# A graph network kernel: order of VectorE's step in the edge loop, and a rearranged prologue

**Profile.** The page is one execution under the profiler, slowest core; times in us unless marked ns, Lnnn a source line. Parts: engine busy times, 40 slices in busy tenths (PEclk is TensorE's granted clock), DMA queues, the critical chain, the costliest instruction groups (busy, mean ns, idle before and its releaser), DMA issues.

```text
span 7091.4 us, 181713 instructions
## 1 busy us (share of the span) xinstructions
PE 6983.4 (98%) x53960; PEld 6425.2 (91%) x53960; DVE 6722.1 (95%) x10317; ACT 5403.2 (76%) x15726; POOL 5272.4 (74%) x5527
## 2 busy tenths in 40 slices
PE   7999999999999999999999999999999999999999
PEld 6999999999999899999999999989999999999998
DVE  8999999999999899999999999989999999999998
ACT  7777777777777677777777777767777777777776
POOL 5777777777777677777777777767777777777775
PEclk9999999999999999999999999999999999999999
DMA  2221111111121122222221112111112221112111
GB/s 66 32 32 32 32 32 32 32 33 32 32 32 32 31 32 32 32 32 32 33 32 32 32 32 32 32 30 32 32 32 32 32 33 32 32 32 32 32 32 31
DMA packets 620032, 232.56 MB, mean 33 GB/s; under 512 B 431106, under 2 KB 619055, under 8 KB 619732
## 3 DMA queue, kind: packets, MB, share of 16 engines
q1 hardware_dynamic: 444596, 186.77, 10.2%
q0 software_dynamic: 175392, 45.25, 9.7%
HBM read 225.53 MB, written 5.94 MB: 33 GB/s over the span
## 4 chain that ended last, share of the span: by engine, by line
PE 81%; DVE 12%; issue 4%; DVEq 2%; DMA 0%; ACT 0%; POOL 0%; POOLq 0%; ACTq 0%
PE ps_p L545 68%; PE ps_g L574 9%; DVE picked L956 4%; PE ps_g L592 2%; DVE zxs L979 2%; DVE zxs L983 2%; DVE hots_b L897 2%; DVEq L1004 1%; PE ps_g L590 1%; DVE masks L950 0%; DVE place_hot L1000 0%; DVE x_all L1024 0%; PE ps_p L665 0%; PE ps_p L667 0%; PE ps_p L597 0%
## 5 line engine op out<-in xcount | busy, mean ns | idle before, releaser
L449 POOL DMA_INDIRECT zxs<-h_table,src_s x5481 | 5216.4, 952 | 1730.3 <-issue 1680.7
L545 PE MATMUL ps_p<-h_split,hots_a 125*128 125x400 f32 x18792 | 3621.1, 348 | 13.3 <-ACT hots_a L713 12.5
L545 PEld LDWEIGHTS ps_p<-h_split,hots_a 125*128 125x128 f32 x18792 | 3380.9, 188 | 15.2 <-issue 6.9
L545 PE MATMUL ps_p<-h_split,hots_b 125*128 125x400 f32 x12528 | 2491.8, 351 | 0.0
L545 PEld LDWEIGHTS ps_p<-h_split,hots_b 125*128 125x128 f32 x12528 | 2230.9, 188 | 175.9 <-issue 175.0
L713 ACT ACTIVATE hots_a<-fars 125x1536 fp32r<-125x1536 f32 x783 | 1165.0, 1488 | 1567.7 <-PE ps_p L545 1567.6
L721 ACT ACTIVATE onehot<-iota,fact_s 128x32 f32<-128x32 f32 x9396 | 2069.6, 309 | 3.7 <-DMA fact_s<-x_all 3.7
L956 DVE TENSOR_TENSOR picked<-ps_p,masks 128x1200 f32<-128x1200 f32 (+1 forms) x1566 | 1870.2, 1194 | 44.0 <-issue 10.2
L704 ACT ACTIVATE fars<-code_s,rowpart_neg 125x384 f32<-125x384 f16 x3132 | 1663.0, 604 | 17.1 <-DMA code_s<-code_table 16.8
L983 DVE TENSOR_TENSOR zxs<-ps_g,zxs 128x1536 f32<-128x1536 f32 x783 | 1376.4, 1758 | 104.5 <-DMA zxs<-h_table,src_s 7.6
L970 DVE TENSOR_REDUCE zxs<-picked 128x48 f32<-128x1200 f32 x783 | 1098.8, 1403 | 80.8
(11 more groups left out here) (117 smaller groups left out, 913.0 us busy)
## 6 DMA issues: line engine op xcount, KB each, us to landing
code_s<-code_table SPq DMA_DIRECT2D x783, 156.2 KB
zxs<-h_table,src_s POOLq DMA_INDIRECT x5481
attr_s<-in_edge_attr SPq DMA_DIRECT2D x783, 48.0 KB
src_s<-in_src SPq DMA_DIRECT2D x783, 6.0 KB
fact_s<-facts_table SPq DMA_DIRECT2D x780, 9.0 KB
facts_table<-x_all SPq DMA_DIRECT2D x1, 2349.0 KB, 7.6
g_sum<-in_dst SPq DMA_DIRECT2D x1, 1566.0 KB, 6.8
h_table<-zxs SPq DMA_DIRECT2D x12, 125.0 KB
```

What stands on the lines that cost most here:

```text
L449: pool.indirect_dma_start(out=to, out_offset=None, in_=h_table, in_offset=bass.IndirectOffsetOnAxis(ap=rows[:, t:t + 1], axis=0)).then_inc ...
L545: last = mm(ps_p[:, bank, 0:PART * D], hot[:, m, k * P:(k + 1) * P], h_split[:, h, m, :], start=(m == 0 and h == 0), stop=(m == PARTS - 1 ...
```

**Old kernel.**

| | before |
|---|---|
| time, median of 3 runs | 7094.94 us (7093.32 to 7096.8) |
| the profiled execution: time / span | 7093.21 us / 7091.4 us |
| TensorE matmul busy | 6983.4 us (98%) |
| VectorE busy | 6722.1 us (95%) |
| ScalarE busy | 5403.2 us (76%) |
| GpSimd busy | 5272.4 us (74%) |
| chain that ended last | PE 81%, DVE 12%, issue 4%, DVE's sequencer 2% |
| mean granted TensorE clock | 0.996 |

**Reference program.**

```python
# x (12500, 16), src/dst (400000,) with dst sorted, edge_attr (400000, 8); 3 layers
def _nnconv(x, src, dst, edge_attr, ew, eb, rw, rb):
    W = (edge_attr @ ew + eb).reshape(edge_attr.shape[0], x.shape[1], rw.shape[1])
    xj = x[src]
    msg = jnp.einsum('ei,eio->eo', xj, W)
    agg = jax.ops.segment_sum(msg, dst, num_segments=x.shape[0])
    return agg + x @ rw + rb
...
h = jnp.maximum(_layernorm(x, axis=-1), 0.0)
for i in range(N_LAYERS - 1):
    h = _nnconv(h, src, dst, edge_attr, edge_w[i], edge_b[i], root_w[i], root_b[i])
    h = _batchnorm(h, bn_gamma[i], bn_beta[i])
    h = jax.nn.relu(h)
h = _nnconv(h, src, dst, edge_attr, edge_w[-1], edge_b[-1], root_w[-1], root_b[-1])
h = jax.nn.relu(h)
return x + (h @ pred_w + pred_b)
```

**Change tried.** In VectorE's step `hot_b_step` comes in front of `add_step` and `x_add_step`. `x_add_step` reads each of its three places from `base_i` right in front of its addition, where it read all three ahead of its waits; after the last round they are still read ahead.

In the prologue, transfers whose number of rows isn't a multiple of 16 are cut in two (125 rows into 112 and 13, 87 into 80 and 7). The cast of `dst` to float goes from VectorE to ScalarE. The lowest and highest of three neighbours are found by two pairwise operations each instead of one reduction each. The 18 reductions of the transposed ends become 6, over up to four blocks each, with the PSUM banks laid out for it. PSUM is zeroed once, and ScalarE's copies of the turned rows take all groups in one instruction (7 instead of 25). In layer 0, ScalarE's `far_step` and `hot_a_step` of chunk 1 come in front of `dist_step` of chunk 0.

```diff
+        even = lambda n: (slice(0, n - n % 16), slice(n - n % 16, n))
+        EVEN_ROWS, EVEN_BLOCK = even(ROWS), even(CBLOCK)
+        def ends_bank(m, k):
+            bank, at = (2 * m + k // 4, k % 4) if k < EB - 1 else (BANKS - 1, m)
+            return ps_p[:, bank, at * P:(at + 1) * P]
...
-            sp.dma_start(x_early, rows_of(x)).then_inc(s_x, 16)
+            for part in EVEN_ROWS:
+                sp.dma_start(x_early[part], rows_of(x)[part]).then_inc(s_x, 16)
...
-            sp.dma_start(rows_of(h_table), h_rows).then_inc(s_table, 16)
+            for part in EVEN_ROWS:
+                sp.dma_start(rows_of(h_table)[part], h_rows[part]).then_inc(s_table, 16)
...
+            act.wait_ge(s_dst, 16)
+            copy(facts[:, :, REL], dst_i).then_inc(s_prep, 1)
...
-                for g in groups(q):
-                    part = slice(g * GW, g * GW + D)
-                    last = copy(turn_nodes(q)[part].rearrange("q (p k) -> q k p", k=BCOLS),
-                                ps_g[part, q % SLOTS, 0:NB].rearrange("q (k p) -> q k p", k=BCOLS))
-                last.then_inc(s_turned, 1)
+                copy(turn_nodes(q).rearrange("q (p k) -> q k p", k=BCOLS),
+                     ps_g[0:rows(q), q % SLOTS, 0:NB].rearrange("q (k p) -> q k p", k=BCOLS)).then_inc(s_turned, 1)
...
+                    far_step(0, 1, True)
+                    hot_a_step(0, 1, True)
                     dist_step(0, 0, True)
                     onehot_step(0, 0)
-                    far_step(0, 1, True)
                 edge_step(0, 0, True)
-                hot_a_step(0, 1, True)
+                if layer > 0:
+                    hot_a_step(0, 1, True)
...
+            v.memset(ps_g[:, :, 0:NB], 0.0).then_inc(s_blank, 1)
+            dve.wait_ge(s_x, 32)
...
-            v.tensor_copy(rel, dst_i).then_inc(s_prep, 1)
             dve.wait_ge(s_prep, 1)
-            for m, op in enumerate((ALU.min, ALU.max)):
-                v.tensor_reduce(chunk_ends[m].rearrange("p (c g) -> p c g", g=GROUPS), per_run, AX.X, op) \
-                    .then_inc(s_prep, 1)
+            for t in range(1, PER_G):
+                if t > 1:
+                    dve.wait_ge(s_ends, t - 1)
+                for m, op in enumerate((ALU.min, ALU.max)):
+                    ends = chunk_ends[m].rearrange("p (c g) -> p c g", g=GROUPS)
+                    last = v.tensor_tensor(ends, per_run[:, :, :, 0] if t == 1 else ends, per_run[:, :, :, t], op)
...
-                def x_add_step(r, first):
-
-                    bases = [base_of(r * SLOTS + i) for i in range(SLOTS)]
-                    dve.wait_ge(s_agg, (r + 1) * SLOTS + done)
-                    if not first:
-                        dve.wait_ge(s_xadd, r + 1 + layer * ROUNDS)
+                def x_add_step(r, bases):
+
                     for i in range(SLOTS):
-                        at = x_all[i * GW:i * GW + D, bass.ds(bases[i], CW)]
+                        base = bases[i] if bases else base_of(r * SLOTS + i)
+                        if i == 0:
+                            dve.wait_ge(s_agg, (r + 1) * SLOTS + done)
+                            dve.wait_ge(s_xadd, r + 1 + layer * ROUNDS)
+                        at = x_all[i * GW:i * GW + D, bass.ds(base, CW)]
                         last = v.tensor_tensor(at, at, ps_g[i * GW:i * GW + D, SLOTS - 1, G_X], ALU.add)
                     last.then_inc(s_xadd, 1)
...
+                    if later := ahead(r, j, last, 2):
+                        hot_b_step(*later, first and j + 2 < SLOTS, layer)
                     if j:
                         add_step(r, j - 1, first)
                     elif not first:
                         add_step(r - 1, SLOTS - 1, False)
-                        x_add_step(r - 1, False)
-                    if later := ahead(r, j, last, 2):
-                        hot_b_step(*later, first and j + 2 < SLOTS, layer)
+                        x_add_step(r - 1, None)
```

More of the change, by code:

```diff
@@ L208, in gnn @@
         s_zero, s_start, s_half = sem("s_zero"), sem("s_start"), sem("s_half")
+        s_ends, s_blank = sem("s_ends"), sem("s_blank")
         w_src, w_attr, w_fact, w_gath, w_rows = (sem("w_src"), sem("w_attr"), sem("w_fact"), sem("w_gath"),
@@ L257, in tables @@
         def tables(layer):
-            return 16 * (1 + layer * TURNS)
+            return 16 * (2 + layer * TURNS)
         def splits(layer):
@@ L265, in gnn @@
         BEHIND = 2
-        def ends_bank(n):
-            return ps_p[:, n // 4, n % 4 * P:(n % 4 + 1) * P]
+        even = lambda n: (slice(0, n - n % 16), slice(n - n % 16, n))
[3 more added lines that the diff above has]
+            return ps_p[:, bank, at * P:(at + 1) * P]
         def further_count(engine_type):
@@ L332, in load_codes @@
                   .then_inc(s_codes[j], 16)
-            sp.dma_start(x_early, rows_of(x)).then_inc(s_x, 16)
+            for part in EVEN_ROWS:
+                sp.dma_start(x_early[part], rows_of(x)[part]).then_inc(s_x, 16)
             for j in range(SLOTS):
                 load_src(one(j), j)
-            sp.wait_ge(s_x, 16)
+            sp.wait_ge(s_x, 32)
             sp.dma_start(dst_i, dst).then_inc(s_dst, 16)
-            sp.dma_start(src_i.rearrange("b (c e) -> b c e", c=CROWS),
-                         src_rows.rearrange("(b c) e -> b c e", c=CROWS)).then_inc(s_rowsrc, 16)
+            for part in EVEN_BLOCK:
+                sp.dma_start(src_i.rearrange("b (c e) -> b c e", c=CROWS)[part],
+                             src_rows.rearrange("(b c) e -> b c e", c=CROWS)[part]).then_inc(s_rowsrc, 16)
             sp.dma_start(cols_i, src_cols).then_inc(s_rowsrc, 16)
@@ L509, in _ @@
             pe.wait_ge(s_const, 6)
+            pe.wait_ge(s_blank, 1)
             pe.wait_ge(s_rows, 1)
@@ L525, in _ @@
                 m, k = n // EB, n % EB
-                last = nc.tensor.transpose(ends_bank(n)[0:BLOCK, :], chunk_ends[m][:, k * BLOCK:(k + 1) * BLOCK],
+                last = nc.tensor.transpose(ends_bank(m, k)[0:BLOCK, :], chunk_ends[m][:, k * BLOCK:(k + 1) * BLOCK],
                                            ident[:])
@@ L532, in _ @@
             for n in range(2 * EB):
-                last = mm(ends_bank(n)[:, 0:BLOCK], ones[0:BLOCK, :], ends_diag[:, n, :], start=True, stop=True)
+                last = mm(ends_bank(n // EB, n % EB)[:, 0:BLOCK], ones[0:BLOCK, :], ends_diag[:, n, :], start=True, stop=True)
             last.then_inc(s_ends_b, 1)
@@ L817, in _ @@
             dve.sem_inc(s_xadd, 1)
-            dve.wait_ge(s_x, 16)
+            v.memset(ps_g[:, :, 0:NB], 0.0).then_inc(s_blank, 1)
+            dve.wait_ge(s_x, 32)
             wide = lambda t: t[:].unsqueeze(2).to_broadcast([ROWS, COLS, D])
@@ L837, in _ @@
             v.tensor_scalar(h_rows, h_rows, 0.0, None, ALU.max).then_inc(s_rows, 1)
-            dve.wait_ge(s_dst, 16)
             rel = facts[:, :, REL]
-            v.tensor_copy(rel, dst_i).then_inc(s_prep, 1)
             dve.wait_ge(s_prep, 1)
             per_run = rel.rearrange("p c (g t) -> p c g t", t=PER_G)
-            for m, op in enumerate((ALU.min, ALU.max)):
-                v.tensor_reduce(chunk_ends[m].rearrange("p (c g) -> p c g", g=GROUPS), per_run, AX.X, op) \
-                    .then_inc(s_prep, 1)
+            for t in range(1, PER_G):
[4 more added lines that the diff above has]
+                    last = v.tensor_tensor(ends, per_run[:, :, :, 0] if t == 1 else ends, per_run[:, :, :, t], op)
+                    if t == PER_G - 1:
+                        last.then_inc(s_prep, 1)
+                if t < PER_G - 1:
+                    last.then_inc(s_ends, 1)
             by_part = (1.0 / PART, -(PART - 1) / (2.0 * PART), ALU.mult, ALU.add)
-            dve.wait_ge(s_rowsrc, 32)
+            dve.wait_ge(s_rowsrc, 48)
             v.tensor_scalar(code_f, src_i, *by_part).then_inc(s_code_steps, 1)
@@ L855, in _ @@
             for m, op in enumerate((ALU.min, ALU.max)):
-                for n in range(m * EB, (m + 1) * EB):
-                    last = v.tensor_reduce(ends_col[:, n:n + 1], ends_bank(n)[0:BLOCK, :], AX.X, op)
+                for k in range(0, EB, 4):
+                    n, many = m * EB + k, min(4, EB - k)
+                    of = ps_p[0:BLOCK, 2 * m + k // 4, :].rearrange("b (n e) -> b n e", e=P) if many == 4 \
+                        else ends_bank(m, k)[0:BLOCK].unsqueeze(1)
+                    last = v.tensor_reduce(ends_col[:, n:n + many], of, AX.X, op)
                 last.then_inc(s_prep, 1)
@@ L904, in _ @@
             ends_flat = ends_row.rearrange("p m r -> p (m r)")
[L905 to L908, removed]
+            for m in range(2):
+                for k in range(0, EB, 4):
+                    n, many = m * EB + k, min(4, EB - k)
+                    of = ps_p[:, 2 * m + k // 4, :].rearrange("p (q c) -> p q c", c=P) if many == 4 \
+                        else ends_bank(m, k).unsqueeze(1)
```

(7 more changed lines are left out.)

**Predicted.** The prediction took TensorE to bound most rounds of the edge loop, with VectorE a close second. From 7095 us it took 12 us for the loop and 10 us for the prologue, giving 7073 us, range 7056 to 7090 us.

**Outcome.** Change in run time: -0.72%.

The changed kernel takes 7045.25 us (median of 4 runs, 7036.4 to 7052.35) against 7095.87 us before (4 runs, 7093.32 to 7098.57): a ratio of 0.9928, 95% interval 0.9911 to 0.9945. That is 50.6 us, where 22 were forecast; 7045 lies under the range of 7056 to 7090.

The account below looks back on a forecast made before the run.

Parts of the forecast that it names:

- What bounds the loop: Edge loop: TensorE bounds most rounds, busy 98% of the span; VectorE is the close second, GpSimd third.
- The gain of the reordering on VectorE (0.2 to 0.5 us a round): Round's first step: place loads run while four comparisons keep VectorE busy, 0.2 to 0.5 us less in each of 261 rounds.
- Little of that moves the end, at most the 30.5 us; I count 12: Edge loop: only TensorE's stalls behind VectorE's product come back, at most 30.5 us; 12 us counted.
- GpSimd's pace would hold back part of it: Edge loop: GpSimd, with 6897 us of gathers and issue, holds back part of the gain; no separate size given.
- The prologue, 10 us: Prologue, on the chain: cast, reductions and input save some 8 us; with merged reductions and ScalarE's earlier one-hot, 10 us.
- The cast: Prologue: the cast of 3.33 us leaves VectorE, counted as 3.3 us.
- The input: Prologue: the input's 8.36 us should fall to about 6 us when spread evenly, counted as 2.4 us.
- The pairwise minimum and maximum: Prologue: two reductions of 6.75 us become four operations of about 4.6 us, counted as 2.1 us.
- the other two edits: Prologue: merged reductions and ScalarE's earlier one-hot bring the prologue's gain from some 8 us to 10 us.
- The way to a slower kernel, 7163 us: Round's first step: place loads before their additions not hidden, 0.3 us more in 261 rounds, 78 us; slower had chance 0.11.

**Why the time fell further than forecast.**

**The main cause: VectorE, which waits for no other engine in the loop, bounds it, and its round is shorter by 0.11 us.** A round's first step reads four places from `base_i` with register loads of 0.30 us each, which VectorE's sequencer makes while the product runs. Before, the first addition to `x_all` was issued behind all four and started 0.35 us after the addition in front of it; it now starts 0.20 us after it, and the step takes 4.09 instead of 4.33 us from the product to the masks. When only the loop was changed the kernel took 7046 us, against 7096 before. That it is VectorE's length, and not something about the loads, was shown by putting time back: the kernel with the new prologue and each place loaded at its addition, but the comparisons behind, took 7030 us; with one small spare VectorE operation in each of its rounds, 0.15 us more, it took 7062 us, with two, 0.42 us more, 7130 us.

**What bounds the loop: wrong.** The forecast took TensorE for the bound, from its 98% busy share, and VectorE for a close second. A busy TensorE was no proof: with two spare VectorE operations its busy time in the page is 6983.4 us, the same as before the change, while the kernel is 0.59% slower. The chain that ended last was no proof either: it is TensorE's for 94% in the changed kernel and for 97% in the kernel of 7030 us, whose time rose one for one with VectorE's work. What tells is that VectorE doesn't wait: in 6350 us of the loop, before the change as after it, its longest pause is 0.134 us. What it lacks to 100% there are short gaps between operations that depend on each other (over the whole kernel before, 104.5 us before 783 products and 80.8 us before 783 reductions, 0.13 and 0.10 us each).

**The gain of the reordering on VectorE (0.2 to 0.5 us a round): the mechanism is there, its size smaller.** The last two of the four loads do run under the comparisons now, but before, three had ended under the product already; 0.15 us of waiting was exposed, and loading each place at its addition removes the same 0.15 us without the reordering. The first step lost 0.24 us, the other two steps grew by 0.06 us each, and 0.11 us were left in the profiled execution, below the range. What else moved is the length of the four comparisons: from the first one's start to the next operation they take 1.13 us in the first step instead of 1.21, and 1.14 instead of 1.09 in the others. Slow are those in which one of GpSimd's gathers ends: 774 of them take 364 ns to the next start in the changed kernel and the other 2342 take 263 ns; before it was 335 and 265 ns. With only the loading of the places changed it was 312 and 264 ns, 41 us less over the kernel than with the whole change. That the comparisons now stand where they meet the gathers worse was not foreseen, and why they slow down was not tried.

**"Little of that moves the end, at most the 30.5 us; I count 12": the step that failed.** The loop's edits were worth 38 us on top of the new prologue (7083.66 against 7045.25 us), three times the count, and 49 us by themselves, although VectorE gained less than forecast: the two errors ran against each other. What moved the end was all of VectorE's gain, 0.11 us times 261 rounds, 29 us in the profiled executions. The cap was no cap. It took TensorE's idle time that ended with VectorE's product for all that VectorE costs. With the new prologue alone the page puts only 9.4 us down to that wait, and the loop's edits still took off 38. With only the loading of the places changed, the span went down by 54 us beyond the prologue's 10, while TensorE's whole idle time before its sums fell by 33 us, from 41.0 to 7.7. The rest is hidden in what the page calls busy: TensorE's busy time went down from 6983.4 to 6964.2 us, 19 us, with the same instructions.

**GpSimd's pace would hold back part of it: not seen.** In the 6350 us of the loop looked at VectorE waited for no gather, and the loading of the places alone gave 53 us (7083.66 to 7030.21), while gathers and issue between them took 6897 us before, 6866 after the change and 6884 in that kernel. What GpSimd does cost is the slower comparisons above. Whether its pace would stop a further gain was not tried.

**The prologue, 10 us: right in its sum, by terms that were partly others.** The prologue alone gave 12 us (7083.66 against 7095.59 us), and the trace has 10.2. The cast left the chain as forecast, 3.3 us; ScalarE does it in 2.85 us beside the layer norm. The input came 2.5 us earlier, 2.4 were forecast. The pairwise minimum and maximum gained nothing: 6.74 us from start to end of the four operations, 4.6 were forecast, and 6.74 before; this term was mis-sized by its whole 2.1 us. In its place came the transposes, which had no term and took 2.18 instead of 3.62 us. Of the 2 us left for the other two edits, the merged reductions gave 0.8 (2.88 instead of 3.65 us), and ScalarE's one-hot for chunk 1, made earlier, let TensorE's second group of picks start 9.9 us earlier, where VectorE's masks were 8.1 us earlier.

**The way to a slower kernel, 7163 us: didn't come.** It had the three loads exposed between the additions. They are not, not even with the comparisons behind them: two of them run while the product and the one-hot behind it are still busy, the last beside the first addition, and with the comparisons left behind the additions the kernel took 7030 us. The whole change is thus not the best of its parts: putting the comparisons in front as well cost 15 us.

**What to carry to other kernels.**

- Two engines that are both busy nearly all the time can't be told apart by their shares, nor here by the chain that ended last. Look for the longest pause of each over many rounds: VectorE's was 0.134 us in 6350 us. Then put a small spare operation into that engine: if the time rises with it, that engine is the bound, and every issue gap on it counts.
- A wait shown before the other engine is no cap on what comes back: 30.5 us were shown, and 38 to 49 us came back.
- Load a register where its first user stands, not a group of them ahead of all users, when the sequencer can run ahead under a long instruction; two edits that remove the same delay don't add up.
- Moving an operation changes what runs beside it. The comparisons lost in two steps of each round half of what the first step had won.

**What the runs showed of the hardware.**

A register load from `base_i` by VectorE's sequencer takes 305 ns in the median of the 1566 in the kernel before (297 to 552 ns). With the register instructions between them four take 1.8 us from the first one's start to the last one's end (4005.55 to 4007.35), just more than fits under a product of 1.76 us: three ended under it.

Comparisons (`TENSOR_SCALAR`, 125x256) slow down when a gather of GpSimd ends inside them. In the changed kernel, behind the prologue, 473 of 774 such comparisons last over 400 ns and none of the other 2342 does. The one-hot of the place shows it too: 235 of 427 with a gather's end inside last over 400 ns, none of the other 354, though the next operation starts 0.19 us after its start either way. The additions to `g_sum` and `x_all` and the masks show no such difference (239 additions to `x_all` with a gather's end inside: 278 ns, the other 544: 279 ns).

Pairwise operations on every third element gave nothing over a reduction: four of them with 1044 results each took 6.74 us from start to end, 1.69 us each, and two reductions of 3132 elements to 1044 took 6.74 us too, 3.37 us each.

The 18 transposes ran at another clock. Busy times, granted clock, DMA share and GB/s of the stretch in which they lie, before and then after (31 to 35 and 25 to 27.5 us):

```profile
31.00:35.00 4.00, 3.81 (x30) 3.64 (x34) 2.51 (x4) 3.95 (x4) 0.00 (x0) 0.60 0.18 72
```

```profile
25.00:27.50 2.50, 2.23 (x23) 2.06 (x27) 2.44 (x4) 0.02 (x1) 2.50 (x1) 1.00 0.00 0
```

The granted clock is 0.60, between the two levels of 1.2 and 2.4 GHz, before, and 1.00 after. TensorE had been idle for 5.93 us ahead of them before and for 1.38 us after, and the same 18 instructions took 3.62 and 2.18 us.

The input of 125 rows took 8.36 us from its issue. Cut into 112 and 13 rows it took 5.42 us from the start that the chain gives it (1.21 us, behind the second issue), and the layer norm starts 2.5 us earlier (6.66 instead of 9.14 us). The Trainium skill, page "DMA: Bandwidth & Descriptors", section "Why a DMA increments its semaphore by 16 and not by 1", says that a transfer goes to the largest number of engines, up to 16, that divides the slowest dimension of both its sides. By it 125 rows would go to 5 engines and 112 to 16. The trace agrees in the direction; how many engines carried each was not read from it.
